# Attention B's order: the first batch's addition sooner, the fourth quad's gathered rows sooner, masks and a bias behind the choice of experts

**Trace summary.** The page is one execution under the profiler, slowest core; times in us unless marked ns, Lnnn a source line. Parts: engine busy times, 40 slices in busy tenths (PEclk is TensorE's granted clock), DMA queues, the critical chain, the costliest instruction groups (busy, mean ns, idle before and its releaser), DMA issues.

```text
span 625.7 us, 12840 instructions
## 1 busy us (share of the span) xinstructions
PE 475.7 (76%) x4083; PEld 298.4 (48%) x4084; DVE 414.1 (66%) x1041; ACT 357.1 (57%) x862; POOL 230.1 (37%) x318
## 2 busy tenths in 40 slices
PE   1678988898898899787788698768657597788800
PEld 0244232333333423224788698646345496688800
DVE  3697888888879689621656378775776466457712
ACT  1457777677767657586467366555332287656500
POOL 2307242321305323741306355264406403627054
PEclk9997999999999969898879799997785799979965
DMA  7460855108260200130002522011001401244212
GB/s 129 105 180 19 166 159 160 53 2 124 33 202 17 55 0 9 38 99 25 14 21 77 144 73 73 28 48 28 0 2 39 127 23 47 87 130 106 61 44 69
DMA packets 60048, 44.06 MB, mean 70 GB/s; under 512 B 7940, under 2 KB 56452, under 8 KB 59972
## 3 DMA queue, kind: packets, MB, share of 16 engines
q1 hardware_dynamic: 55888, 34.85, 22.5%
q0 software_dynamic: 4096, 8.40, 4.7%
HBM read 22.45 MB, written 20.58 MB: 69 GB/s over the span
## 4 chain that ended last, share of the span: by engine, by line
PE 40%; issue 19%; POOL 16%; DVE 10%; ACT 8%; DMA 5%; SPq 1%; DVEq 1%; POOLq 0%; ACTq 0%
PE ps L1786 10%; POOL expert_rows L1003 8%; PE ps L1767 7%; PE ps L1953 6%; ACT probs L1163 5%; POOL block_rows L1013 4%; PE ps L1958 4%; PE ps L1732 4%; DVE tile_max L1396 2%; DVE x_rolled L1454 2%; DMA x_rolled<-in_x 1%; PE ps L1746 1%; DMA block_rows<-expert_rows 1%; DMA expert_rows<-x_normed,slot 1%; PE ps L1949 1%
## 5 line engine op out<-in xcount | busy, mean ns | idle before, releaser
L1396 DVE TENSOR_REDUCE tile_max<-ps 128x2 f32<-128x1024 f32 (+1 forms) x144 | 172.1, 1221 | 31.5 <-PE ps L1746 23.0
L1163 ACT ACTIVATE probs<-ps 128x512 f32<-128x512 f32 (+1 forms) x320 | 154.9, 560 | 64.9 <-PE ps L1767 64.7
L1953 PE MATMUL ps<-block_t,w_of_block 128*128 128x128 f32 x736 | 108.0, 295 | 0.8 <-issue 0.8
L1953 PEld LDWEIGHTS ps<-block_t,w_of_block 128*128 128x128 f32 x736 | 100.0, 211 | 1.7 <-issue 1.6
L1767 PE MATMUL ps<-stacked_k_q 54*128 54x512 bf16 (+3 forms) x384 | 84.1, 342 | 20.1 <-ACT probs L1163 18.3
L1544 DVE SCALAR_TENSOR_TENSOR hidden<-ps,b_of_block,silu 128x128 f32<-128x128 f32 x184 | 56.1, 345 | 62.5 <-ACT silu L1283 38.7
L1003 POOL DMA_INDIRECT expert_rows<-x_normed,slot x64 | 62.9, 982 | 86.9 <-DVE slot L700 44.3
L1013 POOL DMA_INDIRECT block_rows<-expert_results,slot x64 | 61.0, 954 | 70.7 <-DMA expert_results<-y_s 52.3
L1786 PE MATMUL ps<-probs,v_ones 128*9 128x512 f32 (+3 forms) x768 | 80.2, 506 | 5.1 <-ACT ctx_s L1171 3.9
L1958 PE MATMUL ps<-w_s,hidden 128*128 x368 | 65.3, 302 | 22.9 <-DVE y_s L1554 22.2
L987 POOL TENSOR_SCALAR_AFFINE_SELECT probs<-probs 128x512 f32<-128x512 f32 x64 | 39.9, 634 | 111.5 <-ACT probs L1163 111.2
(11 more groups left out here) (162 smaller groups left out, 605.6 us busy)
## 6 DMA issues: line engine op xcount, KB each, us to landing
qk_parts<-scratch SPq DMA_DIRECT2D x48, 128.0 KB, 2.4
expert_results<-y_s SPq DMA_DIRECT2D x92, 64.0 KB
expert_rows<-zeros SPq DMA_DIRECT2D x2, 1472.0 KB, 9.6
stacked_k_q<-qk_parts SPq DMA_DIRECT2D x8, 288.0 KB, 10.2
w_s<-in_wl SPq DMA_DIRECT2D x1, 2048.0 KB, 10.0
block_rows<-expert_rows SPq DMA_DIRECT2D x4, 512.0 KB, 6.4
block_rows<-expert_rows SPq DMA_DIRECT2D x4, 448.0 KB, 5.3
stacked_k_q<-qk_parts SPq DMA_DIRECT2D x16, 96.0 KB, 2.7
```

The lines of the kernel that those rows point to most:

```text
L1163: nc.scalar.activation(probs[:, k % PROBS, h, 0:w], ps[:, ring2_bank(entry), 0:w], ACT.Exp, scale=A_SCALE).then_inc(s_ring2_read, 1)
L1396: nc.vector.tensor_reduce(dst, src, AX.X, ALU.max, negate=True).then_inc(s_ring1_read, 1)
L1953: return nc.tensor.matmul(ps[:, bank, c % HALF_TILES * P:(c % HALF_TILES + 1) * P], w1_block[:, k % W_BUFS, c * P:(c + 1) * P], x_t[:, k % ...
```

**Timings so far.**

| what | value |
|---|---|
| median of 3 runs | 626.83 us (626.0 to 628.42) |
| the profiled execution, its own time | 627.63 us |
| its span | 625.7 us |
| busy: PE, PEld, DVE | 475.7 us (76%), 298.4 (48%), 414.1 (66%) |
| busy: ACT, POOL | 357.1 us (57%), 230.1 (37%) |
| chain that ended last, shares | PE 40%, issue 19%, POOL 16%, DVE 10%, ACT 8%, DMA 5% |
| granted TensorE clock, mean | 0.899 |

**Computes.**

```python
x = L0_attn_a_x                                     # (2, 1024, 128)
x = x + attn_a(_layernorm(x), ...)                  # 16 heads, causal
x = x + ffn(_layernorm(x), ...)                     # 8 experts, 2 picked per token
x = x + attn_b(_layernorm(x), ...)                  # roll, windows of 64, 8 heads
x = x + ffn(_layernorm(x), ...)                     # the same experts again

def ffn(x, ...):
    scores = x @ Wr.T + br
    idx = top_k(scores + biases, 2)
    val = softmax(scores)[idx]; val = val / val.sum()
    return sum_k val[k] * ((silu(x @ Wl1a[idx[k]] + ba) * (x @ Wl1b[idx[k]] + bb)) @ Wl2[idx[k]] + bl2)
```

**Patch.** In the plan of attention B:
- COMBINE(3), the addition of the fourth quad's gathered rows, goes from t=9 to t=8.
- Y(7) and the addition behind it, ADD(1), go from t=12 to t=11, so behind S(8) but ahead of S(9).
- The layer norm of quads g and g+1, their transposes and router scores stand ahead of more of the rest; B_V(2) goes from t=9 to t=11.
- ROUTE_ALL(2) goes from the end of t=14 to t=13, RANK(2) and the slots from t=15 to t=14; B_K_MASK(6) and (7), B_V(3) and B_BIAS(3) come behind them.
- VectorE runs 8 of the 17 slot steps ahead of SCATTER; the other 9 are handed out one to three at a time beside the next pairs.

No instruction is added or removed.

```diff
--- before.py
+++ after.py
@@ -244,21 +244,24 @@
     beside = {0: [("TURN", 2 * QUADS + 1)], 1: [("B_QK", 1), ("B_K_MASK", 2)], 2: [("B_K_MASK", 3)], 3: [("B_V", 1)],
               4: [("COMBINE", 2), ("NSTATS", 2 * QUADS + 2), ("GATHER_REST", 3)],
               6: [("NORMALISE", 2 * QUADS + 2)], 7: [("TURN", 2 * QUADS + 2)],
-              8: [("B_QK", 2), ("B_K_MASK", 4), ("B_BIAS", 2), ("B_K_MASK", 5)],
-              9: [("COMBINE", 3), ("NSTATS", 2 * QUADS + 3), ("B_V", 2)],
-              10: [("NORMALISE", 2 * QUADS + 3), ("NSTATS", g)], 11: [("TURN", 2 * QUADS + 3), ("NORMALISE", g)],
-              12: [("NSTATS", g + 1), ("B_QK", 3), ("B_K_MASK", 6), ("TURN", g)],
-              13: [("NORMALISE", g + 1), ("B_K_MASK", 7), ("B_BIAS", 3), ("TURN", g + 1), ("ROUTER", g)],
-              14: [("B_V", 3), ("ROUTER", g + 1), ("ROUTE_ALL", 2)],
-              15: [("EXP", 2), ("RANK", 2), ("SLOTS_ALL", 2), ("SCATTER", 2)],
-              20: [("WEIGH_ALL", 2), ("NSTATS", g + 2)]}
+              8: [("B_QK", 2), ("COMBINE", 3), ("B_K_MASK", 4), ("B_BIAS", 2), ("B_K_MASK", 5)],
+              9: [("NSTATS", 2 * QUADS + 3)],
+              10: [("NORMALISE", 2 * QUADS + 3), ("NSTATS", g)],
+              11: [("NORMALISE", g), ("NSTATS", g + 1), ("TURN", 2 * QUADS + 3), ("B_V", 2)],
+              12: [("B_QK", 3), ("TURN", g), ("NORMALISE", g + 1)],
+              13: [("TURN", g + 1), ("ROUTER", g), ("ROUTER", g + 1), ("ROUTE_ALL", 2), ("B_K_MASK", 6)],
+              14: [("EXP", 2), ("RANK", 2), ("SLOTS_FIRST", 2), ("SCATTER", 2), ("B_K_MASK", 7), ("B_V", 3)],
+              20: [("WEIGH_ALL", 2), ("B_BIAS", 3), ("NSTATS", g + 2)]}
     place = [p + B_GAP * (p >= 2 * QT) for p in range(pairs)]
     for t in range(place[-1] + 6):
         for kind, lag in (("S", 0), ("T", 2), ("O", 4), ("W", 3), ("Y", 5), ("E", 0)):
-            if t - lag in place:
+            if t - lag in place and (kind, t - lag) != ("Y", 2 * QT - 1):
                 plan.append((kind, place.index(t - lag)))
-        if t - 5 in place and place.index(t - 5) % QT == QT - 1:
-            plan.append(("ADD", place.index(t - 5) // QT))
+            if (kind, t) == ("Y", 2 * QT + 3):
+                plan.append(("Y", 2 * QT - 1))
+        done = 2 * QT - 1 if t == 2 * QT + 3 else place.index(t - 5) if t - 5 in place else 0
+        if done % QT == QT - 1 and (t, done) != (2 * QT + 4, 2 * QT - 1):
+            plan.append(("ADD", done // QT))
         plan += beside.get(t, [])
     return plan
 
@@ -1630,9 +1633,12 @@
                     for _ in steps:
                         pass
                     steps = stats_steps(dve, chain, n)
-                if kind in ("TURN", "NORMALISE"):
+                if kind in ("TURN", "NORMALISE", "ROUTE_ALL", "SLOTS_FIRST", "WEIGH_ALL"):
                     for _ in steps:
                         pass
+                if kind == "SLOTS_FIRST":
+                    steps = STEPS_OF["SLOTS"](n)
+                    take(8)
                 if kind == "B_V":
                     b_v(n)
                 dispatch(kind, n, steps)
```

**Forecast.** The prediction took a serial chain through attention B to the sixteen POOL scatters as the bound, not any engine's load; with the first scatter 5.6 us sooner and a little lost, 626.8 - 5.3 = 621.5 us, range 618.5 to 625.2.

**Effect.** New time over old: 0.9951, so close to no change.

| | before | after | ratio, 95% interval |
|---|---|---|---|
| first comparison, medians of 20 and 20 | 628.23 us | 625.05 us | 0.9951, 0.9931 to 0.9972 |
| second comparison, medians of 25 and 7 | 626.10 us | 621.92 us | 0.9930, 0.9896 to 0.9965 |
| profiled execution of the first: time, span | 627.63, 625.7 us | 619.82, 618.0 us | |
| TensorE's granted clock in it, mean | 0.899 | 0.906 | |

The change makes the kernel faster by 3.1 us (0.0049 x 628.2; 1.8 to 4.3), against 5.3 forecast. The repetition gives 4.4 us (2.2 to 6.5).

What follows compares the result with a forecast made beforehand.

Steps and rivals of the forecast that it cites:

- The chain through the scatters bounds the stretch, and the last layer moves with the first scatter.: Attention B: a serial chain, sixteen POOL scatters from 471.99 us, binds; a sooner first scatter brings the last layer equally forward.
- The first batch's second addition goes from 449.38 to near 446, 3.4 us sooner.: Attention B: the addition, behind pair 9's scores at 449.38 us, goes ahead of them to near 446; most isn't kept.
- POOL's normalisation of quad 12 starts about 1 us sooner.: On POOL: the normalisation of 3.17 us, ahead of the next quad's rstd, starts only about 1 us sooner.
- Quad 13's normalisation ends about 2.5 us sooner.: Quad 13's normalisation, at 454.93 us, then stands ahead of pair 10's maxima and ends about 2.5 us sooner.
- Only transpose, copy and router stand between that and the choice of experts, which comes 5.9 us sooner.: Behind quad 13's normalisation: the choice of experts goes from 462.88 us to near 457, 5.9 us sooner.
- Ranks still wait for a pair, and the first scatter follows.: Counting ranks waits for one pair as before; the first scatter comes at about 466.4 us, 5.6 us sooner.
- The tail's last addition is 4 us sooner and the scatters remain the limit.: Attention B's tail: last addition from 493.26 us to near 489, nine slot steps spread over pairs; scatters remain the limit.
- The way to the other side named in the forecast: Deferred masks and B_V hold up pairs 12 to 15 at lower clock; tail 3 us later, about 629 us; slower 0.07.

**Why the direction was right and the size was not.**

The main cause of the measured gain is the late half of the change: the choice of experts, the ranks and the first slots come ahead of two masks, a B_V and a pair of windows, and so the sixteen scatters, which the last layer's first blocks wait for, start sooner. With that half alone the first scatter came 3.1 us sooner (48.1 us behind a common anchor, the twelfth fetch of gathered rows on POOL, which lies ahead of the change, against 51.25; averages of two traces each), and the kernel's ratio to before was 0.9941 (0.9914 to 0.9967) and, repeated, 0.9962 (0.9927 to 0.9996). With the whole change it came 3.25 us sooner, and the ratios were 0.9951 and 0.9930. With the early half alone (COMBINE(3) at t=8, Y(7) and the first batch's second addition at t=11, the layer norms and B_V(2) as changed, the rest as before) it came 0.6 us later in its one trace, ratio 0.9978 (0.9952 to 1.0003).

These positions scatter: the first scatter came at 49.84 and 52.66 us before, at 49.50 and 46.50 with the whole change. The stretch that the late half shortens is clearer. From the start of quad 13's normalisation on DVE to the choice of experts it took 7.95 and 9.78 us before and 8.71 with the early half alone, but 3.67 and 4.98 with the late half alone and 6.37 and 6.31 with the whole change.

The gain forecast was 5.3 us, 0.85%; 0.49% and, repeated, 0.70% were measured. The median of 625.05 us lies just inside the forecast range, and the first ratio just short of the 0.5% that had been given a chance of 0.75.

Step by step, with shifts taken between averages of two traces of each kernel, and where said in the like pair, one trace of each whose TensorE clocks agreed up to 16 us behind the anchor:

- *The chain through the scatters bounds the stretch, and the last layer moves with the first scatter.* Right in kind: the first scatter is 3.25 us sooner, the first gated product 2.7 us, the end of the span 2.75 us.
- *The first batch's second addition goes from 449.38 to near 446, 3.4 us sooner.* Right in the like pair (3.2 us), but 2.1 us in the average. The move is real and buys nothing by itself, see next.
- *POOL's normalisation of quad 12 starts about 1 us sooner.* Failed: 0.0 us in the like pair, 1.1 us later in the average. The addition now stands on DVE ahead of quad 12's last statistics. From quad 11's normalisation to POOL's start of quad 12's it takes 6.0 us in all four traces of kernels with the addition moved, and 5.0 in all four without. This spends what the sooner fourth quad wins: 0.9 us at quad 11's normalisation in the like pair, nothing in the average.
- *Quad 13's normalisation ends about 2.5 us sooner.* Mis-sized: 0.7 us sooner in the average, 1.7 in the like pair. Its rstd runs on POOL behind those 3.13 us of normalisation, so that it inherits the step above.
- *Only transpose, copy and router stand between that and the choice of experts, which comes 5.9 us sooner.* This is the step that failed most plainly, as more than these stood between. By the forecast's own positions the stretch would take about 4.6 us from start to start (near 452.4 to near 457); it took 6.37 and 6.31 us. In the list B_QK(3) stands ahead of both quads' transposes, and it waits on PE for B_V(2), which the change had moved from t=9 to t=11; it then ran 3.28 us in the first trace (granted clock 0.57) and 3.06 in the second (0.62). With B_V(2) put back at t=9 the stretch took 5.0 us in its one trace, and with the late half alone, which leaves B_V(2) there too, 3.7 and 5.0. So the choice came 3.3 us sooner instead of 5.9.
- *Ranks still wait for a pair, and the first scatter follows.* Right: from the choice to the first scatter it is 9.1 us in all eight traces, before and after. So holding back nine of the slot steps buys nothing up to the first scatter.
- *The tail's last addition is 4 us sooner and the scatters remain the limit.* Half right. The last addition comes 71.0 and 72.1 us behind the anchor, against 71.1 and 74.8 before, so 1.4 us sooner in the average. In one trace of the change the scatters limit, and this addition waits 1.75 us for B_BIAS(3), which now stands behind them on POOL. In the other the pairs ran at 0.50 of the clock, the chain went through them, and about 1 us was lost between last scatter and first gated product. The way to the other side named in the forecast, a tail held up at a lower clock, exists, but at that size and not at 3 us beyond the old end.

What became of the 5.9 us at the choice of experts: 2.5 were to come from quad 13's sooner normalisation and 3.4 from the shorter stretch behind it. Measured in averages it is 0.7 and 2.5 us (8.9 us became 6.3), together 3.3, and 3.25 at the first scatter. The missing 1.8 us lie in the part ahead of that normalisation, where quad 12's did not start sooner; the missing 0.9 behind it are B_V(2)'s 1.3 and more, made up in part because the stretch before was on average longer than the 7.95 us that the forecast was read from. In the like pair it is the other way round, 0.8 missing ahead and 1.8 behind. How the loss divides is therefore rough, as single executions of one order lie 3 us apart at the first scatter; that the stretch takes 6.3 us and not 4.6 is in both traces.

The Trainium skill, page "Trainium Architecture — The Big Picture", section "Inside one NeuronCore", says that each engine has its own instruction stream and that the engines synchronise only through semaphores. The trace agrees: PE idled 2.77 us in front of B_QK(3), started it at 446.74, and took quad 12's transposes, which did not need it and whose rows were ready at 447.80, only behind it at 449.82.

Not settled: whether the early half is worth anything. Its ratio alone allows a gain of up to 3 us; its single trace shows none. The whole change with B_V(2) put back differs from the late half alone only by the other early moves. In one session the two had medians of 621.24 and 621.11 us and ratios of 0.9918 and 0.9941 with overlapping intervals, and the first scatter came at 47.6 us against 48.1: nothing beyond the noise. Which of the late moves does it was not taken apart either.

**What to carry to other kernels.**

When work is moved within one list that all engines walk in order, follow every entry between the moved one and its user on each engine: an entry put late for DVE's sake (B_V(2)) held PE's next projection and with it transposes that needed neither. A move of one link (the addition, 2.1 us sooner in the average and 3.2 in the like pair) is worth nothing if the next link's wait is set by another or if the link itself now stands in the way. And before two traces are subtracted, take an anchor ahead of the change: here 7.35 of 7.7 us of difference were there before it acted.

**What the runs showed of the hardware.**

The granted clock differs between executions of the same order. 12 to 16 us behind the anchor it was 1.00 in one trace of the changed kernel and 0.58 in the other, and the four long matmuls of B_QK(2) near there took 1.88 us in the first trace of before against 3.44 us in that of after. Between its two traces the choice of experts in the changed kernel moved by 3.0 us (40.40 and 37.38) with the same instructions, about as much as the whole change is worth. That the clock made all of these 3.0 us is not shown.

The lower level (0.50, 1.2 GHz) also stood for a long stretch in which PE had hardly a gap: 23.1 us busy out of 24 in the tail of one trace of the changed kernel. The Trainium skill, page "TensorE: Matmul & The Clock Gate", section "Part 1: The HAM clock gate", says that the gate follows how busy the PE has been recently. By the busy column of these windows alone the clock should then have risen, and it did not; what else entered was not tried.
